# A decoder layer on one core: b added on GpSimd while x1 is copied, y normalised on ScalarE

## The diff under test

`b_row` holds b_qv in every partition. GpSimd writes `x1b` = x1 + `b_row` in two instructions, directly after the root for y, in place of the DMA; the two products with `b_pair` of each step go, as does their preparation. VectorE writes `shift_y` = -mean * rstd, and ScalarE makes y as rstd * x2 + `shift_y`, ahead of its second exponential. VectorE's first write into x1 in a step waits for `x1b_ready`.

```diff
@@ SyncE
-                if "xa" in on:
-                    sp.wait_ge(x1_done, m + 1)
...
-                        wait_drained(sp, "h0", i - 1)
-                        wait_drained(sp, "h1", i - 1)
-                    sp.dma_start(x1b[:], x1[:]).then_inc(x1b_copied, 16)
@@ GpSimd
                 if "ffn" in on:
                     root("y", l)
+                if "xa" in on:
+                    pool.wait_ge(x1_done, m + 1)
...
+                        wait_drained(pool, "h0", i - 1)
+                        wait_drained(pool, "h1", i - 1)
+                    for t in range(TT):
+                        pool.tensor_tensor(x1b[:, t, :], x1[:, t, :], b_row[:], ALU.add).then_inc(x1b_ready, 1)
                 if "att" in on:
                     mask(n, 1)
@@ ScalarE
+                if "ffn" in on:
+                    wait(act, out_ready, TT * l)
+                    act.wait_ge(shift_done, l + 1)
+                    for t in range(TT):
+                        act.activation(y[:, t, :], x2[:, t, :], ACT.Identity, bias=shift_y[:, t:t + 1],
+                                       scale=rstd["y"][:, t:t + 1]).then_inc(normed["y"], 1)
                 if "att" in on:
                     exp_scores(n, 1, "pv0", i - 1)
@@ VectorE
                 if g == 0:
-                    wait(dve, x1b_copied, 16 * n)
+                    wait(dve, x1b_ready, TT * n)
...
-                    wait(dve, out_ready, TT * l)
-                    normalise("y", lambda t: y[:, t, :], lambda t: x2[:, t, :], l)
+                    dve.wait_ge(rstd_done["y"], l + 1)
+                    dve.scalar_tensor_tensor(shift_y[:], moments["y"][:, :, 0], -1.0, rstd["y"][:], ALU.mult,
+                                             ALU.mult).then_inc(shift_done, 1)
...
-                    dve.wait_ge(x1b_copied, 16 * (m + 1))
+                    dve.wait_ge(x1b_ready, TT * (m + 1))
@@ TensorE
                     for t in range(TT):
-                        pe.matmul(claim(f"h{t}", i)[:], per_row[:], b_pair[:], start=True, stop=False)
-                        features(t, hqT, lambda c: parts(wqv2, ALL, c, ALL), False)
+                        claim(f"h{t}", i)
+                        features(t, hqT, lambda c: parts(wqv2, ALL, c, ALL), False, True)
```

More of the change, by code:

```diff
@@ L95, in build @@
         b_sim_col = sb("b_sim_col", [P, 1])
-        b_pair = sb("b_pair", [P, D], F32R)
-        per_row = sb("per_row", [P, P], F32R)
+        b_row = sb("b_row", [P, D])
         w2_col = sb("w2_col", [P, C])
@@ L147, in build @@
         rstd = {n: sb(f"rstd_{n}", [P, TT]) for n in "xey"}
+        shift_y = sb("shift_y", [P, TT])
         r_den = sb("r_den", [P, G, TT, R])
@@ L176, in build @@
         normed = {n: sem(f"normed_{n}") for n in "xey"}
+        shift_done = sem("shift_done")
         scores_ready, probs_ready, probs_masked = map(sem, ("scores_ready", "probs_ready", "probs_masked"))
-        den_ready, x1_done, x1b_copied = map(sem, ("den_ready", "x1_done", "x1b_copied"))
+        den_ready, x1_done, x1b_ready = map(sem, ("den_ready", "x1_done", "x1b_ready"))
         eT_hi, eT_split, cT_hi, aT_hi, hqT_hi = map(sem, ("eT_hi", "eT_split", "cT_hi", "aT_hi", "hqT_hi"))
@@ L186, in build @@
         prev_ready = {n: sem(f"prev_{n}") for n in ("xk", "xr")}
-        b_hi, b_ready, rest_ready = sem("b_hi"), sem("b_ready"), sem("rest_ready")
+        rest_ready = sem("rest_ready")
         split["hc"] = hc_ready
@@ L293, in step @@
                 if "att" in on:
[L294 to L297, removed]
+                    wait(sp, x1_done, n)
                     sp.dma_start(x_res[:], xv[n]).then_inc(x_res_loaded, 16)
@@ L328, in _ @@
             pool.memset(prev[:, :, 0:1], 0.0).then_inc(consts_ready, 1)
-            pool.memset(x_res[:, 0, 0:P], 2.0 / P).then_inc(consts_ready, 1)
             pool.wait_ge(ident_zero, 1)
@@ L341, in _ @@
             pool.dma_start(w1_row[:], w_sim[0:D].partition_broadcast(P)).then_inc(small_loaded, 16)
-            pool.dma_start(x1[:, 0, :], b_qv.partition_broadcast(P)).then_inc(small_loaded, 16)
+            pool.dma_start(b_row[:], b_qv.partition_broadcast(P)).then_inc(small_loaded, 16)
             pool.dma_start(b_sim_col[:], b_sim.partition_broadcast(P)).then_inc(small_loaded, 16)
-            pool.wait_ge(consts_ready, 6)
+            pool.wait_ge(consts_ready, 5)
             def root(n, b):
@@ L369, in step @@
                     root("y", l)
+                if "xa" in on:
+                    pool.wait_ge(x1_done, m + 1)
+                    if isinstance(m, int) and m == 0:
+                        pool.wait_ge(small_loaded, 7 * 16)
+                        pool.wait_ge(w_turned, len(turned))
+                        pool.wait_ge(w_split, 2 * len(split_whole))
+                    else:
+                        wait_drained(pool, "h0", i - 1)
+                        wait_drained(pool, "h1", i - 1)
+                    for t in range(TT):
+                        pool.tensor_tensor(x1b[:, t, :], x1[:, t, :], b_row[:], ALU.add).then_inc(x1b_ready, 1)
                 if "att" in on:
@@ L433, in staged_hi @@
                     copy(dst[:, 2 * h:2 * h + 2, :], stage[n % len(stage)]).then_inc(w_hi, 1)
-            act.wait_ge(consts_ready, 6)
+            act.wait_ge(consts_ready, 5)
             copy(ub_sum[:], neg_shift[:])
@@ L498, in step @@
                         turned_hi(t)
-                    act.wait_ge(small_loaded, 7 * 16)
-                    copy(b_pair[:], x1[:, 0, :]).then_inc(b_hi, 1)
-                    copy(per_row[:], x_res[:, 0, 0:P]).then_inc(b_hi, 1)
                 if "ffn" in on:
@@ L722, in step @@
                             .then_inc(rest_ready, 1)
-                    dve.wait_ge(b_hi, 2)
-                    dve.tensor_tensor(b_pair[P // 2:, :], x1[P // 2:, 0, :], b_pair[P // 2:, :].bitcast(F32),
-                                      ALU.subtract).then_inc(b_ready, 1)
                 if "ffn" in on:
-                    wait(dve, out_ready, TT * l)
-                    normalise("y", lambda t: y[:, t, :], lambda t: x2[:, t, :], l)
+                    dve.wait_ge(rstd_done["y"], l + 1)
+                    dve.scalar_tensor_tensor(shift_y[:], moments["y"][:, :, 0], -1.0, rstd["y"][:], ALU.mult,
+                                             ALU.mult).then_inc(shift_done, 1)
                 if "att" in on:
@@ L883, in _ @@
             ALL = slice(None)
-            pe.wait_ge(consts_ready, 6)
+            pe.wait_ge(consts_ready, 5)
             def turn_weights(n):
@@ L970, in weighted, with features @@
                     tokens_by(name, claim(name, i), source, lambda c: parts(wT[weights], ALL, c, ALL), t)
-                def features(t, lhs, rhs, stop):
+                def features(t, lhs, rhs, stop, first=False):
                     name = f"h{t}"
-                    tokens_by(name, ps[BANK[name]], lhs, rhs, t, False, stop)
+                    tokens_by(name, ps[BANK[name]], lhs, rhs, t, first, stop)
                 def feature_half(t):
@@ L1053, in step @@
                     wait_drained(pe, "hq1", i)
-                    if isinstance(m, int) and m == 0:
-                        pe.wait_ge(b_ready, 1)
                     for t in range(TT):
-                        pe.matmul(claim(f"h{t}", i)[:], per_row[:], b_pair[:], start=True, stop=False)
-                        features(t, hqT, lambda c: parts(wqv2, ALL, c, ALL), False)
+                        claim(f"h{t}", i)
+                        features(t, hqT, lambda c: parts(wqv2, ALL, c, ALL), False, True)
                 if "pre" in on:
```

## What the kernel has to compute

```python
x  = x + self_attention(ln(x))            # 16 heads of 32, causal, q = k = v
hc, hq = ln(x), ctx
Sim = (hc @ w1)[:, :, None] + (hq @ w2)[:, None, :] + einsum(hc * w3, hq) + b_sim
hq_hat = softmax(Sim, axis=2) @ hq
hc_bar = softmax(max(Sim, axis=2), axis=1) @ hc
x  = x + concatenate([hc, hq_hat, hc * hq_hat, hc * hc_bar]) @ W_qv + b_qv
y, y_prev = ln(x), ln(x) shifted by one token
xr, xk = mu_r * y + (1 - mu_r) * y_prev, mu_k * y + (1 - mu_k) * y_prev
x  = x + sigmoid(xr @ W_r) * (square(relu(xk @ W_k)) @ W_v)
```

## Where the time went without the edit

| | before |
|---|---|
| time, median of 3 runs | 1963.63 us (1963.48 to 1969.58) |
| profiled execution: its own time / its span | 1967.02 us / 1965.3 us |
| TensorE (matmul) busy | 98% |
| VectorE / ScalarE / GpSimd busy | 68% / 47% / 31% |
| chain that ended last | TensorE 97%, VectorE 1%, ScalarE 1%, GpSimd 1% |
| mean granted TensorE clock | 0.979 |

### Its profile

One profiled execution on the slowest core, in us unless ns is written; L12 is line 12 of the kernel. 1 busy time (PEld: TensorE's weight loads), 2 busy tenths in 40 slices (PEclk: granted clock), 3 DMA queues, 4 the chain that ended last, 5 costly groups with the idle time before them and its releaser, 6 DMA issues.

```text
span 1965.3 us, 37478 instructions
## 1 busy us (share of the span) xinstructions
PE 1918.6 (98%) x13424; PEld 1710.9 (87%) x13424; DVE 1343.1 (68%) x2867; ACT 921.7 (47%) x1588; POOL 617.7 (31%) x690
## 2 busy tenths in 40 slices
PE   6799999999999999999999999999999999999987
PEld 5788889988889988889988889988889998889976
DVE  3477677677677667677667767667767667777664
ACT  3354444554444554444554444554444554444542
POOL 2332333332333332333333323333223333232321
PEclk7699999999999999999999999999999999999988
DMA  5111101111101111101111101111101111101000
GB/s 203 44 44 43 53 21 50 47 53 43 53 21 53 43 53 43 53 21 53 43 53 43 53 21 53 43 53 43 53 23 51 43 53 43 53 32 43 33 22 22
DMA packets 44085, 92.06 MB, mean 47 GB/s; under 512 B 3488, under 2 KB 3488, under 8 KB 44064
## 3 DMA queue, kind: packets, MB, share of 16 engines
q1 hardware_dynamic: 43744, 91.24, 13.2%
q0 software_dynamic: 320, 0.53, 0.2%
HBM read 58.20 MB, written 16.78 MB: 38 GB/s over the span
## 4 chain that ended last, share of the span: by engine, by line
PE 97%; DVE 1%; ACT 1%; POOL 1%; issue 0%; POOLq 0%; DVEq 0%; ACTq 0%
PE D L873 43%; PE T L873 21%; PE D L942 19%; PE T L865 6%; PE ps_scores L919 4%; PE ps_scores L923 1%; PE D L865 1%; PE D L1057 1%; PE T L964 1%; ACT probs L443 0%; POOL probs L357 0%; DVE y L645 0%; DVE wrT_lo L601 0%; DVE xn L645 0%; POOL area_e L406 0%
## 5 line engine op out<-in xcount | busy, mean ns | idle before, releaser
L942 PE MATMUL D<-xn,probs 128*128 128x64 f32 x3072 | 378.4, 281 | 6.0 <-POOL probs L357 4.7
L942 PEld LDWEIGHTS D<-xn,probs 128*128 128x128 f32 x3072 | 364.4, 197 | 18.3 <-issue 5.7
L357 POOL TENSOR_SCALAR_AFFINE_SELECT probs<-probs 128x512 f32<-128x512 f32 x256 | 156.7, 636 | 338.0 <-ACT probs L443 338.0
L443 ACT ACTIVATE probs<-ps_scores,neg_shift 128x1536 f32<-128x1536 f32 x128 | 196.9, 1538 | 134.8 <-PE D L942 133.8
L417 ACT ACTIVATE area_m<-tmp 128x512 fp32r<-128x512 f32 x128 | 80.9, 632 | 206.6 <-DVE tmp L688 191.2
L406 POOL TENSOR_TENSOR area_e<-tmp,area_e 128x512 fp32r<-128x512 f32 x64 | 81.5, 1298 | 292.4 <-ACT area_e L417 292.4
L873 PE MATMUL D<-wqv_hi,area_x 128*128 128x512 f32 x512 | 168.6, 390 | 0.0
L873 PE MATMUL D<-wrT_hi,area_x 128*128 128x512 f32 x512 | 166.9, 397 | 0.0
L873 PE MATMUL T<-wvT_hi,area_k 128*128 128x512 f32 x512 | 166.5, 396 | 0.0
L873 PE MATMUL D<-wqv_hi,area_e 128*128 128x512 f32 x512 | 166.0, 395 | 0.0
L349 POOL TENSOR_TENSOR rstd_e<-var_e,neg_half 128x2 f32<-128x2 f32 x32 | 35.9, 1122 | 386.3 <-DVE var_e L640 386.3
(11 more groups left out here) (174 smaller groups left out, 4560.9 us busy)
## 6 DMA issues: line engine op xcount, KB each, us to landing
e<-in_x SPq DMA_DIRECT2D x32, 512.0 KB, 3.9
ctx_sb<-in_ctx SPq DMA_DIRECT2D x32, 512.0 KB, 3.4
x_res<-in_x SPq DMA_DIRECT2D x32, 512.0 KB, 4.7
x1b<-x SPq DMA_DIRECT2D x32, 512.0 KB, 3.3
out<-x SPq DMA_DIRECT2D x64, 256.0 KB, 2.0
wqv<-in_L_xattn_W_qv SPq DMA_DIRECT2D x4, 512.0 KB, 7.4
x1b<-in_L_ffn_W_k SPq DMA_DIRECT2D x1, 512.0 KB, 4.2
y<-in_L_ffn_W_k SPq DMA_DIRECT2D x1, 512.0 KB, 6.3
```

Source lines behind the costliest of these rows:

```text
L357: last = pool.affine_select(out=diag, in_=diag, compare_op=ALU.is_ge, fill=0.0, base=0, pattern=[[0, R], [1, P]], channel_multiplier=-1)
L443: act.activation(probs[:], ps_scores[:, :, 0:3 * P], ACT.Exp, bias=neg_shift[:], scale=SCALE)\
L942: last = pe.matmul(dst[:, at:at + 2 * HD], probs[:, r, cols], head(k, g * R + r), start=k == 0, stop=k == t)
```

## On the chip

Slower: a run takes 1.7% more time than it did.

The changed kernel takes 1999.92 us (median of 4 runs, 1995.08 to 2001.15) against 1964.91 us before (4 runs). The ratio is 1.0169, with a 95% interval of 1.0145 to 1.0194: it is slower by 35.0 us and above the range of the prediction, whose likeliest outcome was a small gain or none.

What follows compares the result with a forecast made beforehand. The prediction took TensorE to bound the kernel: 1963.6 us, less 14.7 us for removed products, plus 10 us for later y, gives 1959 us. It put the likeliest at 1958.5 us, range 1949 to 1965.

Steps and rivals of the forecast that it cites:

- TensorE bounds the kernel: Whole kernel: TensorE makes up 97% of the chain that ended last, so what leaves its queue is gained in full.
- the 64 products are worth 14.7 us: TensorE's queue: two products removed per sequence, 64 in all, at 0.23 us each, gain 14.7 us.
- TensorE has about no slack for y: Step's beginning: y ready at 1006.17, TensorE's transposes start at 1006.40 without a visible gap; slack about nothing.
- VectorE's small instruction takes 0.15 us: Step's beginning: VectorE starts a small instruction for y at 1005.17, estimated at about 0.15 us.
- ScalarE's two passes take 1.15 us: Step's beginning, after VectorE's small instruction: ScalarE's two 128x512 passes for y take 1.15 us, like the pair of copies.
- about 0.3 us a step and 10 us: Step's beginning: y ready 0.35 us later, TensorE waits about 0.3 us; some 32 steps give back about 10 us.
- The adds last 2.5 us: GpSimd's two adds follow the root, which ends at 1004.85, and last 2.5 us like its pair at 1009.50.
- VectorE's first write to x1 moves by 0.9 us: VectorE's first write to x1 moves from 1006.60 by 0.9 us, vanishing in a later wait for ScalarE.
- Slower at the strongest: Longer ScalarE passes and hand-overs make TensorE wait 0.7 us a step, adding 22 us: 1971 us; chance of slower 0.09.

## Review

### Why the prediction was wrong

The prediction was 1958.5 us, a small gain or none; the changed kernel took 1999.9 us against 1964.9 us.

**The main cause.** At the head of each step GpSimd began the two adds x1 + b 0.36 us before VectorE began its small instruction for y (`shift_y`), and held it until the first add was over: 0.94 us in place of 0.15 us, at a place where TensorE waits for y. With one wait added, so that the adds start behind that instruction, the kernel takes 1967.2 us: 32.8 us of the loss go. By the steps these are 30 x 0.78 = 23.4 us of later y; the rest is near the 8.9 us of half clock in the loop that the trace of the changed kernel has and that of the kernel with the wait has not. The hold was not the only miss: without it the kernel still took 1967.2 us, just above the range that ended at 1965, mostly because y on ScalarE cost twice what the prediction had for it.

Point by point:

- *TensorE bounds the kernel, and what leaves its queue is gained in full; the 64 products are worth 14.7 us.* Right. With b on GpSimd and its adds behind the passes over y, a step takes 58.23 us in place of 58.71 us, 30 x 0.48 = 14.4 us. That kernel gained 20.8 us in all (23.3 us in the profiled execution: 14.7 between the first and the last-but-one root of y, 6.1 ahead of them, 2.5 behind). What gives the parts outside the loop was not isolated.
- *TensorE has about no slack for y.* Right: in the five kernels where y was ready later in the step, by 0.76 to 1.61 us, TensorE's transposes were later by the same less 0.10 us.
- *VectorE's small instruction takes 0.15 us.* The step that failed, and the costliest. That is its time alone (0.15 us in the run with y on ScalarE alone); next to GpSimd's add it took 0.94 us. The prediction placed the adds at 1004.85 and VectorE's instruction at 1005.17, both rightly, and did not ask whether the two engines can run together. The Trainium skill, "SBUF — State Buffer", section "Who interferes with whom", says that a VectorE instruction with two SBUF inputs contends with a GpSimd instruction that reads SBUF, that an instruction in one of VectorE's two-port modes contends with GpSimd too, that whoever is first blocks the other for the whole instruction, and that other VectorE instructions are free. The traces agree for two inputs (0.94 us for 0.15) and for small instructions with one input (two in 0.33 us, not held). A 128x512 pass over y with one input was held as well (1.20 us where 0.54 us is the median before); that it ran in a two-port mode is argued from the Trainium skill, and no run here shows the mode. The trace of the kernel before already had such a hold. VectorE's pair `tmp<-wqv,hc`, which reads two tensors, took 1.42 us at 1040.90, and 3.10 us where GpSimd's 128x512 adds had started first:

```profile
1044.38 2.98 POOL L364 TENSOR_TENSOR x<-x,y 128x512 f32<-128x512 f32 x2 [2.18 <-DVE y L683]
1044.82 3.10 DVE L688 SCALAR_TENSOR_TENSOR tmp<-wqv,hc 128x512 f32<-128x512 f32 x2
```

- *ScalarE's two passes take 1.15 us, as a pair of copies does.* Too low: 1.52 us, 0.81 us for each, where a copy of the same size takes 0.63 us. These passes take a scale and a bias that differ by partition. The Trainium skill, "ScalarE: Activation LUTs", section "What ACT_TABLE_LOAD costs", adds about 93 ns for each such operand, and its figures give an estimate of 0.80 us for a pass; the measured 0.81 us agrees. With the hand-overs, y on ScalarE costs 0.73 us a step by itself, 20.4 us for the kernel with only that part, where the prediction had about 0.3 us a step and 10 us.
- *The adds last 2.5 us, and VectorE's first write to x1 moves by 0.9 us, which vanishes.* Right: 2.50 us, a delay of 0.84 us, and the products for k stand 1.51 us later in the step, no more than the transposes of y do within 0.1 us. A delay of 2.3 us vanished as well, in the kernel with the adds last.
- *Slower at the strongest: ScalarE's passes and hand-overs make TensorE wait 0.7 us a step, 1971 us.* This happened: y on ScalarE alone made the transposes 0.67 us later. The hold came on top and made it 1.45 us, and no term stood for the hold or for the clock.

The parts add up. In a step of the loop they are -0.48 us for b rightly placed, +0.73 us for y on ScalarE and +0.78 us for the hold, together +1.03 us against 1.02 us measured. In the times they are -20.8, +20.4 and +32.8 us, together +32.4 us against +35.0 us.

What stays open: why only some waits were followed by half clock, and what moves the start of the loop. GpSimd's first instruction for the root of y came 3.7 us earlier than before in the changed kernel, and 2.7 us earlier in the kernel with only y moved, where the b products, their preparation and the DMA copy had all been kept. The earlier start therefore cannot be put down to what was removed alone.

### What to carry to other kernels

When work is moved to GpSimd, look up what VectorE does in that same microsecond. Here both an instruction with two tensor inputs and a 128x512 pass with one tensor input stood until GpSimd's add was over, the first although it writes only two numbers per partition. If it feeds the critical engine, let GpSimd wait for it, or look for a form with one tensor input; here the one wait was worth 33 us and the other form 26 us. Price a pass on ScalarE from a row with the same kinds of operands, not only the same shape.

### What the runs showed of the hardware that was not expected

A write of two numbers per partition was held for 0.79 us by a 128x512 add on the other engine, and the same arithmetic as two instructions of one tensor input and a scalar per partition was not held at all.

Short waits of TensorE were dear here. Where it waited 0.51 us (y on ScalarE alone; the adds held back) or 0.62 us (one tensor input) at the head of each step, the granted clock stayed at 1.00 from 120 to 1860 us. With 1.29 us (the changed kernel) six steps of the loop have a stretch at 1.2 GHz behind such a wait, the first six. With 1.35 us (b on GpSimd alone) sixteen have one, the first ten and then every third. The other steps have the same wait and no such stretch. One stretch cost 61.29 - 59.80 = 1.49 us, more than the wait itself. Windows of TensorE in the run of b alone, in a step that has one and in the next, which has the same wait and none. The second window begins a little before the fall, so its 0.60 is a mean of both levels:

```profile
1031.06:1035.20 4.14, 2.90 (x28) 1.00 0.00 0
1035.40:1038.80 3.40, 3.40 (x20) 0.60 0.00 0
1038.80:1090.00 51.20, 51.20 (x348) 0.99 0.12 41
...
1091.50:1096.50 5.00, 3.76 (x41) 1.00 0.00 0
1096.70:1150.00 53.30, 53.30 (x367) 1.00 0.12 39
```
